# Two projection chunks in the first pass of a key loop, a spare one ahead of later passes, and feature copies moved ahead of the second rows

### Which function is being tuned?

```python
xn = layernorm(x)
txt_proj  = einsum('btd,de->bte', ctx, Ws)
feat_proj = einsum('bfd,de->bfe', xn, W)
h   = tanh(txt_proj[:, None] + feat_proj[:, :, None] + b)
rho = einsum('bftd,d->bft', h, w[:, 0])
att = softmax(where(mask, rho, -1e30), -1)          # over the keys
txt_h = att @ ctx
x = x + tanh(txt_h @ Wcw.T + bcw) * xn + tanh(txt_h @ Wcb.T + bcb)
x = x + moe(layernorm(x))                           # top-1 gate, 8 experts, capacity 640
```

### Which lines change?

Chunks 0 and 1 are computed in a loop's first pass, after its key products; passes 2 and later (counted from 0) compute chunk 1 once more, ahead of their key products; pass 1 has no chunk. After the loop chunks 2 and 3 are left, and chunk 2's end releases three copies at once, chunk 3's the fourth. On VectorE `second_rows` moves from before the feature copies to after the splits of the transposed rows (`x_parts`).

```diff
+    FIRST_CHUNKS = 2
...
                 shift_scores(ep, bb, end)
                 if 2 <= bb:
                     read_counts(bb - 2)
-                if 1 <= bb:
-                    second_rows(ep, bb - 1)
                 for c in range(DC):
                     evac_f(bb + 2, c)
                 logit_evac(bb + 2)
                 if bb + 3 < B:
                     x_parts(bb + 3)
+                if 1 <= bb:
+                    second_rows(ep, bb - 1)
                 read_raw(bb + 2)
...
                 with pe.Fori(0, n) as g:
+                    if bb + 2 < B:
+                        with pe.If(g > 1):
+                            project_chunk(FIRST_CHUNKS - 1)
                     key_products(k0 + g)
                     if bb + 2 < B:
-                        pe.wait_ge(s_tfree, (bb + 3) * DC)
-                        project_chunk(0)
+                        with pe.If(g < 1):
+                            pe.wait_ge(s_tfree, (bb + 3) * DC)
+                            for c2 in range(FIRST_CHUNKS):
+                                project_chunk(c2)
                     tokens_first(k0 + g, g)
...
-                for c2 in range(1, DC):
-                    ins = project_chunk(c2)
-                ins.then_inc(s_ffull, DC)
+                for c2 in range(FIRST_CHUNKS, DC):
+                    project_chunk(c2).then_inc(s_ffull, 1 if c2 > FIRST_CHUNKS else FIRST_CHUNKS + 1)
```

### Where does the old version spend its time?

One profiled execution on the slowest core, in us unless ns is written; L12 is line 12 of the kernel. 1 busy time (PEld: TensorE's weight loads), 2 busy tenths in 40 slices (PEclk: granted clock), 3 DMA queues, 4 the chain that ended last, 5 costly groups with the idle time before them and its releaser, 6 DMA issues.

```text
span 1202.5 us, 20184 instructions
## 1 busy us (share of the span) xinstructions
PE 1082.6 (90%) x5929; PEld 861.0 (72%) x5930; DVE 682.8 (57%) x1434; ACT 575.7 (48%) x923; POOL 108.4 (9%) x222
## 2 busy tenths in 40 slices
PE   6978898899786349999999999999999999999995
PEld 5755465466432137888889998889999999888994
DVE  6765163466164435567565445767445544576864
ACT  2227989868869424434433333443333333344541
POOL 0000001122034210001001000101000100010101
PEclk9999999999987659999999999999999999999998
DMA  9830000111013334235234223535222422253330
GB/s 306 302 139 1 0 36 1 71 71 71 0 71 136 122 105 156 74 105 174 84 105 151 70 70 101 196 114 180 70 70 70 166 70 70 92 195 119 131 123 22
DMA packets 79513, 126.51 MB, mean 105 GB/s; under 512 B 7766, under 2 KB 40662, under 8 KB 79474
## 3 DMA queue, kind: packets, MB, share of 16 engines
q1 hardware_dynamic: 68433, 99.92, 24.7%
q0 software_dynamic: 8336, 26.01, 5.9%
q10 hardware_dynamic: 2704, 0.10, 0.2%
HBM read 91.62 MB, written 37.90 MB: 108 GB/s over the span
## 4 chain that ended last, share of the span: by engine, by line
PE 56%; issue 3%; DVE 2%; DMA 2%; ACT 0%; POOL 0%; DVEq 0%; POOLq 0%; ACTq 0%; SPq 0%
PE PS L1375 29%; PE PS L1424 26%; DMA xin<-dispatched 1%; PE PS L1363 1%; DVE hh L1051 1%; DVE y_out L1094 1%; DVE xl L1071 0%; ACT relu_out L649 0%; POOL out_dram L480 0%; DVE y_out L1081 0%; DVE w2l L1042 0%; DMA dispatched<-x_all,slot_idx 0%; PE PS L1390 0%; DVE hx L1065 0%; POOL dispatched L469 0%
## 5 line engine op out<-in xcount | busy, mean ns | idle before, releaser
L649 ACT ACTIVATE relu_out<-PS,b1T 128x512 f32<-128x512 f32 (+1 forms) x256 | 137.3, 580 | 432.6 <-PE PS L1375 365.2
L563 ACT ACTIVATE h_ring<-featT,txtT 128x512 f32<-128x512 f32 x400 | 246.7, 708 | 41.8 <-PE PS L1286 30.4
L1375 PE MATMUL PS<-xh,w1h 128*128 (+2 forms) x704 | 235.0, 334 | 9.3 <-DVE xl L1071 5.3
L1375 PE MATMUL PS<-xh,w1l 128*128 (+2 forms) x704 | 234.4, 333 | 0.0
L1375 PE MATMUL PS<-xl,w1h 128*128 (+2 forms) x704 | 234.0, 332 | 0.0
L1051 DVE CAST hh<-relu_out 128x512 fp32r<-128x512 f32 x192 | 82.2, 428 | 250.8 <-ACT relu_out L649 250.8
L1424 PE MATMUL PS<-w2h,hh 128*128 128x512 f32 x506 | 203.1, 401 | 0.0
L1424 PE MATMUL PS<-w2l,hh 128*128 128x512 f32 x506 | 197.9, 391 | 0.0
L1424 PE MATMUL PS<-w2h,hl 128*128 128x512 f32 x506 | 197.6, 391 | 0.0
L1375 PEld LDWEIGHTS PS<-xh,w1h 128*128 128x128 f32 x704 | 133.6, 190 | 19.8 <-issue 12.5
L1375 PEld LDWEIGHTS PS<-xl,w1h 128*128 128x128 f32 x704 | 133.6, 190 | 6.7
(11 more groups left out here) (192 smaller groups left out, 1138.8 us busy)
## 6 DMA issues: line engine op xcount, KB each, us to landing
w1s<-in_L_ffn_w_dram SPq DMA_DIRECT2D x64, 512.0 KB, 4.3
w2s<-in_L_ffn_w_dram SPq DMA_DIRECT2D x64, 512.0 KB, 3.6
dispatched<-blank POOLq DMA_DIRECT2D x1, 10320.0 KB, 33.5
xin<-dispatched SPq DMA_DIRECT2D x7, 1290.0 KB, 7.6
x_all<-in_x_dram SPq DMA_DIRECT2D x8, 1024.0 KB, 15.8
out_dram<-x_all SPq DMA_DIRECT2D x8, 1024.0 KB, 4.8
b2wide<-in_L_ffn_b_dram SPq DMA_DIRECT2D x8, 256.0 KB, 8.0
xin<-dispatched SPq DMA_DIRECT2D x5, 258.0 KB, 3.9
```

The source lines that it names most:

```text
L563: ins = act.activation(h_ring[:, t, c, :], featT[bb % 2][:, c, :], ACT.Tanh, bias=txtT[:, c, bb, col])
L649: ins = act.activation(relu_out[:, f, cols], src, ACT.Relu, bias=b1T[:, ds(j * QF + f, 1)])
L1375: ins = pe.matmul(dst, wt[k][:, c, f * P:(f + 1) * P], xt[:, ds(e % 2, 1), c, a:z].rearrange("p k n -> p (k n)"), start=(c == 0 and m == 0 ...
```

### What were the times without the change?

| | before |
|---|---|
| median of 3 runs | 1203.68 us |
| the profiled execution | 1204.33 us, span 1202.5 us |
| TensorE busy | 1082.6 us (90%) |
| VectorE busy | 682.8 us (57%) |
| ScalarE busy | 575.7 us (48%) |
| the 400 tanh tiles (L563) | 246.7 us busy, 41.8 us of idle time before them |
| granted clock of TensorE, 128 to 340 us | 1.00 of full speed |
| granted clock of TensorE, 340 to 424 us | 0.72 |

### Faster or slower?

Change in run time: +1.9%.

The changed kernel takes 1227.12 us (median of 4 runs, 1225.29 to 1228.21) against 1203.28 us before on the same chip: ratio 1.0191, 95% interval 1.0176 to 1.0205. The forecast was 1194 us.

The account below looks back on a forecast made before the run. ScalarE's tanh tiles were taken to bound the key loops. Gains of 6 us (three turns at 2), 0.5 and 4 sum to 10.5, less about 0.5 for branches, so 10: 1194 us, range 1190 to 1200.

Parts of the forecast that it names:

- ScalarE bounds the loops and waits at a turn for key products behind TensorE's work: Turns between batches: ScalarE waits, 5.02 us from batch 2 to 3, for key products behind three chunks, logits and transposes.
- At a turn its wait falls from 5 to below 1 us, as two chunks leave the path: Turns after loops of two or more passes: about 5.5 us leave the path; key products start near 212 us.
- The rows copied behind the second rows make ScalarE wait 2.2 us in the next pass: Next pass: first group's rows copied near 222.5 us, not 219.89; ScalarE waits about 2.2 us for the following key products.
- The batch of two gains 0.5 us: Turn into the batch of two groups: net gain about 0.5 us, against 2 us for larger batches.
- 4 us are gained in the turn into the batch of one group, as VectorE has no splits there: Last such turn, where ScalarE waited 4.42 us: VectorE has no splits, so 4 us gained.
- the case against the forecast: Pass 1 without a chunk idles TensorE, the clock falls, half-speed turns lengthen ScalarE's waits: about 1210 us; slower given 0.06.
- those 1.1 us: Turns after loops of two or more passes: 1.1 us come back, as no chunk hides the copy of the rows.
- The spare's place ahead of the key products costs nothing: Passes 2 and later: the forecast's sum holds no term for the spare chunk's place.

### Why was the prediction wrong?

The forecast was 1194 us, 10 us faster; the kernel became 23.8 us slower (1227.12 against 1203.28).

The main cause is where TensorE's spare chunk went (a chunk is 12 matmuls of the feature projection; the spare one only writes the same values again): from behind the key products of each later pass to ahead of them, with none in pass 1. Put back behind the key products of all later passes, everything else as changed, the kernel took 1207.8 us, 19.3 us less. The way there has two steps of about the same size. Left out altogether, the spare saves 9.1 us (1218.0): it stood ahead of the key products for which ScalarE and the loop's end wait. ScalarE's waits at the ends of the four loops of three or more passes fall from 15.5 to 7.5 us. Added behind the key products, the spare saves another 10.2 us: there it covers the copy of the rows and the loop's end, where TensorE else stands idle, and the granted clock from 130 to 340 us is 0.93 instead of 0.84. Most of this shows in the turns, the stretches between two loops: in those into batches 2 to 5, ScalarE's waits for the next batch's key products fall from 14.5 to 8.0 us. How much of this second step is clock alone was not separated. The clock has a hand in the first step too. With scratch products put into the idle gaps of the changed kernel, and the spare left ahead, it took 1219.39 us, with the clock at 0.94 instead of 0.87; the waits at the ends of those four loops were 8.3 us, nearly as short as without the spare, as the chunk ahead (in batch 3) took 3.0 us and not 4.5.

The spare's place costs this much only together with VectorE's new order, in which the second rows (the second layer norm, the routing and the new rows) stand behind the feature copies. With VectorE's old order and TensorE as changed the kernel took 1215.5 us, and with the spare behind the key products as well 1213.7 us, which is no clear difference. There the turn waits for VectorE: in that into batch 3 the transposes begin 10.8 and 10.7 us after ScalarE's `ws`, whether TensorE's first chunk took 5.3 us or 2.8. VectorE's new order is no fixed loss either. With the old order of TensorE it alone gave 1228.26 us; with one chunk moved into the first pass and the spare behind, it was worth 5.9 us (1207.8 against 1213.7 with the second rows first), and at a lower clock (0.93 against 0.97). The 4.5 us over the kernel before that are left with the spare put back were not divided further; waits for the late copy of the rows are still in them, 3.0 to 4.3 us in the second passes of batches 2, 3 and 5, and 11.09 us at the end of the batch of two.

Step by step:

- *ScalarE bounds the loops and waits at a turn for key products behind TensorE's work.* This held: the waits of ScalarE account for about the 21 us by which the profiled spans differ.
- *At a turn its wait falls from 5 to below 1 us, as two chunks leave the path.* Missed: 3.1 to 4.5 us were left in the turns into batches 2 to 5. From the end of a loop's last key products to the next batch's it took about 15.4 us (205.8 to 221.14) where 13.2 was reckoned (198.8 to 212): TensorE's loop exit, hidden behind a chunk before, showed as 1.0 us, and the first chunk ran at the lower clock for half its length (4.2 us instead of 2.8).
- *The rows copied behind the second rows make ScalarE wait 2.2 us in the next pass.* The mechanism was right, the term too small: 3.8 to 4.1 us in batches 2, 3 and 5. In the turn into batch 3 VectorE stood idle 5.1 us for TensorE, so its work took longer although it was the same. TensorE had waited 2.28 us for that copy, and the key products behind it took 6.35 us instead of 3.62.
- *The batch of two gains 0.5 us.* Missed: its late key products are its last, and the wait of ScalarE at its end went from 3.97 to 10.03 us. Without the spare chunk it is 11.08, and with VectorE's old order and TensorE as changed 5.34, so this is VectorE's order.
- *4 us are gained in the turn into the batch of one group, as VectorE has no splits there.* Missed: the wait of 4.42 us went, but the order of ScalarE's own instructions was not read. It does an exponential of the routing logits first, and waited 4.36 us for the second rows that had been moved behind the copies.
- *The clock falls only in the case against the forecast, about 1210 us, which was doubted: in pass 1 TensorE is behind and runs nearly without a gap.* This step failed, and the next one with it. TensorE was behind and still stood idle 1.1 us in each later pass and 2.3 us in pass 1 of batches 2 to 5, for the copy of the rows; the sum had those 1.1 us once per turn, and nothing for the clock. From 130 to 340 us it went from 1.00 to 0.87. Covering the idle time with the spare was worth 10.2 us, clock included. The 1210 us was still too low: it left out the spare's place, and took the other waits as forecast.
- *The spare's place ahead of the key products costs nothing.* It was not priced at all, and no reason was given. It costs 9.1 us, about 8 of them in ScalarE's waits at the ends of the loops of three or more passes, and most of that as the chunk ran slow; in the loop that was read (batch 3) the last key products ended 4.6 us after ScalarE's last tile instead of 1.2.

### What carries over to other kernels?

Work that looks redundant on an engine that is not the bottleneck can be doing a job: a spare product behind the products that another engine waits for hid a copy and a loop exit, and kept the clock up (0.93 with it, 0.84 without); ahead of them it was on the path. Before moving such filler, ask at each place which wait it covers and who waits behind it. When work of a full engine is moved within a turn (the 7.8 us of second rows), look for what it will hold at its new place, over all engines, the next pass and their program order included: here either the transposes or the copy of the rows had to wait. And put back one part of a change at a time, but don't add the prices: the spare's place cost 19.3 us with the second rows late and at most a few with them first.

### What did the runs show of the hardware?

The granted clock fell with less idle time than was expected. Before the change TensorE waited up to 1.4 us for ScalarE in a pass, with a chunk of 2.8 us between those waits and the eight narrow products of `tokens_first`, and the clock was 1.00 from 128 to 340 us. After it, TensorE waited 1.1 us in a later pass and went through those narrow products with no chunk between; in six of the eight passes where the spare chunk follows, part of that chunk then ran at the lower level, in the other two none. The chunk at 242.81 us took 4.5 us instead of 2.8, and full speed returned while it ran. The way out of a loop on TensorE, with the two register loads behind it, was invisible while matmuls were queued ahead of it and showed as about 1.0 us of issue time where none were (three times from 128 to 340 us in the changed kernel).
